# Self attention of a decoder block: head norms spread by DMA with Newton steps on GpSimd, output bias added by GpSimd, and the difference product placed behind the job of its slot

**Trace summary.** The page is one execution under the profiler, slowest core; times in us unless marked ns, Lnnn a source line. Parts: engine busy times, 40 slices in busy tenths (PEclk is TensorE's granted clock), DMA queues, the critical chain, the costliest instruction groups (busy, mean ns, idle before and its releaser), DMA issues.

```text
span 1933.7 us, 23848 instructions
## 1 busy us (share of the span) xinstructions
PE 1639.7 (85%) x6816; PEld 694.9 (36%) x6816; DVE 1085.4 (56%) x2117; ACT 935.1 (48%) x1211; POOL 402.4 (21%) x643
## 2 busy tenths in 40 slices
PE   3288999999999999955888988888898688899999
PEld 1022232323232322321233333333343245557666
DVE  3166776667676767644877777777777100131220
ACT  1177777677777676700455554555555400022221
POOL 2203122222222121026342514425320000000000
PEclk9598999999999999966889989999999889989999
DMA  3303030303030302013423333233221066400000
GB/s 135 71 1 71 1 72 1 72 0 71 0 72 0 71 15 57 1 56 108 122 69 101 95 95 90 78 98 90 75 84 36 20 144 161 110 11 11 22 22 22
DMA packets 91351, 117.39 MB, mean 61 GB/s; under 512 B 8417, under 2 KB 82722, under 8 KB 89986
## 3 DMA queue, kind: packets, MB, share of 16 engines
q1 hardware_dynamic: 86146, 105.92, 20.3%
q10 hardware_dynamic: 5120, 10.49, 2.2%
HBM read 82.43 MB, written 33.95 MB: 60 GB/s over the span
## 4 chain that ended last, share of the span: by engine, by line
PE 66%; DVE 8%; DMA 7%; issue 6%; POOL 4%; ACT 4%; SPq 4%; DVEq 0%; ACTq 0%; POOLq 0%
PE psum L532 10%; PE psum L632 6%; PE psum L773 6%; PE psum L782 6%; PE psum L658 6%; PE psum L644 5%; PE psum L522 3%; PE psum L498 3%; PE psum L622 3%; PE psum L545 3%; PE psum L513 3%; DMA heads<-scr_k 2%; PE psum L609 2%; DMA sq<-in_b 2%; DVE mx L1344 2%
## 5 line engine op out<-in xcount | busy, mean ns | idle before, releaser
L1245 DVE SCALAR_TENSOR_TENSOR SS<-psum,cs,G 128x512 f32<-128x512 f32 x512 | 358.6, 746 | 250.8 <-PE psum L545 174.8
L1344 DVE TENSOR_REDUCE mx<-psum 128x1 f32<-128x512 f32 x512 | 334.4, 687 | 112.7 <-PE psum L632 108.9
L904 ACT ACTIVATE PP<-psum 128x1024 f32<-128x1024 f32 x256 | 259.6, 1020 | 216.2 <-PE psum L644 199.6
L826 ACT ACTIVATE PP<-SS 128x1024 f32<-128x1024 f32 x256 | 270.3, 1056 | 80.0 <-DVE SS L1245 78.0
L532 PE MATMUL psum<-PP,v 128*64 128x512 f32 x1024 | 289.6, 646 | 2.5 <-ACT PP L826 0.8
L632 PE MATMUL psum<-heads 96*128 96x512 bf16 x512 | 194.8, 414 | 56.7 <-DVE mx L1344 53.3
L820 ACT ACTIVATE G<-psum,cs 128x512 f32<-128x512 f32 x256 | 175.0, 683 | 124.9 <-PE psum L522 115.5
L522 PE MATMUL psum<-heads 128*128 128x512 f16 x256 | 104.2, 407 | 83.6 <-DMA heads<-scr_k 41.7
L644 PE MATMUL psum<-heads 99*128 99x512 bf16 x508 | 160.3, 399 | 13.1 <-issue 11.4
L658 PE MATMUL psum<-PP,vx 128*32 128x512 f32 x1024 | 142.8, 631 | 5.2 <-ACT PP L904 5.2
L632 PEld LDWEIGHTS psum<-heads 96*128 96x128 bf16 x512 | 51.0, 100 | 242.9 <-DVE mx L1344 194.2
(11 more groups left out here) (189 smaller groups left out, 2084.8 us busy)
## 6 DMA issues: line engine op xcount, KB each, us to landing
scr_xk<-part SPq DMA_DIRECT2D x96, 128.0 KB
heads<-scr_xk SPq DMA_DIRECT2D x32, 384.0 KB, 4.1
heads<-scr_q SPq DMA_DIRECT2D x32, 256.0 KB, 6.1
heads<-scr_k SPq DMA_DIRECT2D x32, 256.0 KB, 6.8
v<-in_mask SPq DMA_DIRECT2D x8, 1024.0 KB, 4.9
scr_k<-part SPq DMA_DIRECT2D x48, 128.0 KB
scr_xq<-part SPq DMA_DIRECT2D x48, 128.0 KB
heads<-scr_xq SPq DMA_DIRECT2D x32, 192.0 KB, 2.9
```

What stands on the lines that cost most here:

```text
L826: nc.scalar.activation(PP[:, kb // 2, 2 * (kb % 2):2 * (kb % 2) + 2], SS[:, kb % 2], ACT.Exp).then_inc(exp_done, 1)
L904: nc.scalar.activation(PP[:, kb % 2, 2 * p:2 * p + 2], psum[:, 2 * p:2 * p + 2], ACT.Exp, scale=float(XD) ** -0.5).then_inc(xexp_done, 1)
L1245: vec.scalar_tensor_tensor(SS[:, kb % 2, half], PAIR[kb % 2][half][:], cs[:, half, h:h + 1], G[:, kb % 2], ALU.mult, (ALU.add, ALU.subtrac ...
L1344: vec.tensor_reduce(mx[:, i % NB, 4 * g + i // NB:4 * g + i // NB + 1], MAXB[i % 2], AX.X, ALU.max, negate=True).then_inc(m_done, 1)
```

**Starting point.**

| what | value |
|---|---|
| profiled execution, its own time | 1935.46 us |
| span of the profile | 1933.7 us, mean granted clock 0.923 |
| busy over the span | PE 1639.7 us, DVE 1085.4, ACT 935.1, POOL 402.4 |
| self attention, first to last difference product | 91.3 to 813.8 us |
| busy from 150 to 850 us | PE 635.7 us, DVE 476.9, ACT 490.9, POOL 141.7 |
| spreading products (L504), 150 to 850 us | 52 of 642 ns, 29.3 us in all |
| bias products (L516), same stretch | 64 of 462 ns, 24.3 us in all |
| reciprocal of the norms (L1262), DVE | 3352 ns each |
| square root (L852), ACT | 629 ns, and two table loads of 1283 ns |
| GpSimd product, 128x32 f32 (L1011) | 252 ns |
| TensorE idle until ACT's tanh (L522 row), 150 to 850 us | 35.9 us |

**Task.**

```python
q = (x @ Wq.T).reshape(b, n, H, 2, DH)   # H = 8, DH = 16; k alike, v has heads of 32
L1 = einsum(l2norm(q1), l2norm(k1)) * cos_scale
L2 = einsum(l2norm(q2), l2norm(k2)) * cos_scale
G  = tanh(delta_gain * (L1 - L2))
attn = softmax(L1 + G) - lambda_full * softmax(L2 - G)
y = attn @ v                              # then an RMS norm for each head
return y @ Wo.T + bo                      # added to x
# l2norm(t) = t / max(norm(t), 1e-6)
```

**Modification.** The sums of squares no longer go through reciprocal, square root and spreading products. Instead the sync queue writes them to DRAM, reads them back as 128x128, GpSimd makes the inverse square root of them by three Newton steps (the `rsqrt` that it also uses for the layer norm), the queue writes the result to DRAM and reads it back into `sq`, each row repeated for the 16 rows of its head. `parts` waits for all four of these reads. The output bias is added to the residual by GpSimd in one 128x1024 operation for each batch, and no longer by products with a row of ones. The job list has 22 jobs instead of 26. On TensorE the difference product of the next slot comes behind the values and the job of the slot.

```diff
 SELF_JOBS = (
     (0, "xT", 0), (1, "xT", 1), (2, "head", 7), (3, "q", 0), (4, "q", 1), (5, "k", 0), (6, "head", 0), (7, "k", 1),
-    (8, "ss", 0), (9, "v", 0), (10, "head", 1), (11, "ss", 1), (12, "v", 1), (14, "head", 2), (16, "sx", 0),
-    (17, "sx", 1), (18, "head", 3), (19, "sx", 2), (20, "sx", 3), (21, "yT", 0), (22, "head", 4), (23, "yT", 1),
-    (25, "o", 0), (26, "head", 5), (27, "o", 1), (30, "head", 6))
-NEXT, BEFORE = {"xT", "q", "k", "ss", "sx", "v"}, {("head", 7), ("yT", 0), ("yT", 1), ("o", 0), ("o", 1)}
-SQRT_SLOT = 13
...
+        newton = mbias[:].rearrange("p t s -> p (t s)").bitcast(F32)[:, 0:3 * P].rearrange("p (a s) -> p a s", a=3)
+        norm2, inverse, scratch = newton[:, 0], newton[:, 1], newton[:, 2]
...
+            def spread_norms(n, jobs):
+                k, count = jobs.of["ss", 1][2:]
+                sp.wait_ge(job_read[k], 1 + count)
+                for j in range(4):
+                    sp.dma_start(scr_n[0, H * j:H * j + H], norm[32 * j:32 * j + H]).then_inc(norm_written, 16)
+                sp.wait_ge(norm_written, at(n, 64, 64))
+                sp.dma_start(norm2, scr_n[0].rearrange("r (a s) -> (r a) s", a=4)).then_inc(norm_read, 16)
+                sp.wait_ge(inverse_ready, n + 1)
+                sp.dma_start(scr_n[1].rearrange("r (a s) -> (r a) s", a=4), inverse).then_inc(inverse_written, 16)
+                sp.wait_ge(inverse_written, at(n, 16, 16))
+                for j in range(4):
+                    sp.dma_start(sq[:, j], scr_n[1, H * j:H * j + H].rearrange("g (o s) -> g o s", o=1
+                                                                              ).broadcast_to([H, DH, S])
+                                 ).then_inc(spread_ready, 16)
             def spread_heads(n, par):
 
                 if not isinstance(n, int) or n:
                     sp.wait_ge(heads_ready, at(n, 128, 0))
+                    if not isinstance(n, int):
+                        sp.wait_ge(l_ps, n * TILES * 2 - TILES * 2)
...
+            ahead, first, middle, last, behind = schedule(SELF_JOBS, BEFORE)
+            spread_norms(0, ahead)
             spread_heads(0, 0)
+            spread_norms(1, first)
             spread_heads(1, 1)
             with sp.Fori(0, B // 2 - 1) as bb:
                 for par in range(2):
-                    sp.wait_ge(l_ps, (2 * bb + par + 1) * TILES * 2)
+                    spread_norms(2 * bb + 2 + par, middle(2 * bb + 1 + par))
                     spread_heads(2 * bb + 2 + par, par)
...
-                elif kind == "sx" and i == 0:
-                    pe.wait_ge(norm_ready, n + 1)
...
-                elif kind == "sx":
-                    r = slice(32 * i, 32 * i + 32)
-                    last = nc.tensor.matmul(o, spread16[r], norm[r], start=True, stop=True)
...
-                                                    start=(c == 0), stop=(c == KC - 1 and kind == "v"))
-                        if kind == "o":
-                            last = nc.tensor.matmul(ot, ones_row[:], bo_row[:], start=False, stop=True)
...
                         nc.tensor.matmul(PAIR[kb % 2][half][:], heads[r, 2 * par + 1, h, kb * P:(kb + 1) * P],
                                          heads[r, 2 * par, h, :], start=True, stop=True).then_inc(l_ps, 1)
-                    if t + 1 < TILES:
-                        difference(T, par, t + 1)
-                    elif more:
-                        pe.wait_ge(heads_ready, at(b, 128, 256))
-                        difference(T + TILES, 1 - par, 0)
                     if t >= LAG:
                         self_values(T, b, par, t - LAG)
                     elif before:
@@ -556,6 +567,11 @@
                     if t in jobs.slot:
                         job = jobs.slot[t]
                         self_job(job, jobs, *job_sequence(job, b, par))
+                    if t + 1 < TILES:
+                        difference(T, par, t + 1)
+                    elif more:
+                        pe.wait_ge(heads_ready, at(b, 128, 256))
+                        difference(T + TILES, 1 - par, 0)
...
-                elif kind == "sx":
-                    ins = nc.scalar.activation(sq[:, i], JOB[k], ACT.Copy)
...
-            def norms(jobs):
-                act.wait_ge(job_read[jobs.of["ss", 1][2]], 1 + jobs.of["ss", 1][3])
-                nc.scalar.activation(norm, norm, ACT.Sqrt, scale=HAT ** 2).then_inc(norm_ready, 1)
...
-            def parts(n, jobs):
+            def inverse_norms(n):
+                pool.wait_ge(norm_read, at(n, 16, 16))
+                if not isinstance(n, int) or n:
+                    pool.wait_ge(inverse_written, at(n, 16, 0))
+                link(nc.gpsimd.nop())
+                rsqrt(inverse, norm2, scratch)
+                nc.gpsimd.nop().then_inc(inverse_ready, 1)
+            def add_bias(n):
+                pool.wait_ge(xn_ready, at(n, NB, NB))
+                xb = xs[:, bass.ds(n, 1)].rearrange("p o t d -> p (o t) d")
+                nc.gpsimd.tensor_tensor(xb, xb, bo_all[:].rearrange("p (o d) -> p o d", o=1).broadcast_to([P, NB, D]),
+                                        ALU.add).then_inc(bias_added, 1)
+            def parts(n):
+                pool.wait_ge(spread_ready, at(n, 64, 64))
                 if not isinstance(n, int) or n:
                     pool.wait_ge(scr_written, at(n, 160, 0))
                 for j in range(4):
-                    pool.wait_ge(job_read[jobs.of["sx", j][2]], 1 + jobs.of["sx", j][3])
                     link(nc.gpsimd.tensor_tensor(raw[:, j], raw[:, j], sq[:, j], ALU.mult))
                     link(nc.gpsimd.tensor_copy(part16[:, 0, j], raw[:, j]))
...
                     rms_norm(b - 1, 1 - par)
-                    parts(b + 1, middle(b))
+                    add_bias(b)
+                    inverse_norms(b + 1)
+                    parts(b + 1)
                     deviations(b + 2)
...
-                    ins = vec.tensor_scalar(norm[r], JOB[k][r], COS_EPS ** 2, None, ALU.max)
-                    if i:
-                        link(ins)
-                        ins = vec.reciprocal(norm, norm)
-                    ins.then_inc(job_read[k], 1)
+                    if i == 0 and (not isinstance(n, int) or n):
+                        dve.wait_ge(norm_written, at(n, 64, 0))
+                    vec.tensor_scalar(norm[r], JOB[k][r], COS_EPS ** 2, HAT ** -2, ALU.max, ALU.mult
+                                      ).then_inc(job_read[k], 1)
                 elif kind == "head":
                     finish_head(i, JOB[k], job_read[k], count, par)
                 else:
+                    dve.wait_ge(bias_added, n + 1)
                     xb = xs[:, bass.ds(n, 1), 2 * i:2 * i + 2].rearrange("p o t d -> p (o t d)")
                     vec.tensor_tensor(xb, JOB[k], xb, ALU.add).then_inc(job_read[k], 1)
```

More of the change, by code:

```diff
@@ L56 @@
     (0, "xT", 0), (1, "xT", 1), (2, "head", 7), (3, "q", 0), (4, "q", 1), (5, "k", 0), (6, "head", 0), (7, "k", 1),
[3 rows of a table removed]
-NEXT, BEFORE = {"xT", "q", "k", "ss", "sx", "v"}, {("head", 7), ("yT", 0), ("yT", 1), ("o", 0), ("o", 1)}
-SQRT_SLOT = 13
+    (8, "ss", 0), (9, "v", 0), (10, "head", 1), (11, "ss", 1), (13, "v", 1), (14, "head", 2), (15, "yT", 0),
+    (17, "yT", 1), (18, "head", 3), (20, "o", 0), (22, "head", 4), (23, "o", 1), (26, "head", 5), (30, "head", 6))
+NEXT, BEFORE = {"xT", "q", "k", "ss", "v"}, {("head", 7), ("yT", 0), ("yT", 1), ("o", 0), ("o", 1)}
 class Jobs:
@@ L151, in build @@
     scr_k = nc.dram_tensor("scr_k", (H, 2, 3, DH, S), F16, kind="Internal").ap()
+    scr_n = nc.dram_tensor("scr_n", (2, 4 * H, S), F32, kind="Internal").ap()
     scr_xq = nc.dram_tensor("scr_xq", (XH, 3, XD, S), BF16, kind="Internal").ap()
@@ L175, in build @@
         sub = sb("sub", [P, 1])
-        bo_row = sb("bo_row", [1, D])
-        cst = sb("cst", [P, 2 * P + 32])
-        ident, spread16, gather16 = cst[:, 0:P], cst[:, P:2 * P], cst[:, 2 * P:2 * P + 32]
+        bo_all = sb("bo_all", [P, D])
+        cst = sb("cst", [P, P + 32])
+        ident, gather16 = cst[:, 0:P], cst[:, P:P + 32]
         ones_row = sb("ones_row", [1, P])
@@ L260, in build @@
             "s_const", "s_x", "s_step", "s_ptan", "s_pexp", "s_par"))
-        stats_ready, rstd_ready, xn_ready, sq_ready, norm_ready, parts_ready = (sem(n) for n in (
-            "stats_ready", "rstd_ready", "xn_ready", "sq_ready", "norm_ready", "parts_ready"))
+        stats_ready, rstd_ready, xn_ready, sq_ready, parts_ready = (sem(n) for n in (
+            "stats_ready", "rstd_ready", "xn_ready", "sq_ready", "parts_ready"))
         scr_written, heads_ready = sem("scr_written"), sem("heads_ready")
+        norm_written, norm_read, inverse_ready, inverse_written, spread_ready, bias_added = (sem(n) for n in (
+            "norm_written", "norm_read", "inverse_ready", "inverse_written", "spread_ready", "bias_added"))
         job_ps = [sem("job_ps0"), sem("job_ps1")]
@@ L311, in _ @@
             n_const = 0
```

(29 more changed lines are left out.)

**Estimate beforehand.** It took the chain from the sums of squares to the heads to bound each turn: 20 us over seven turns, 10 for the clock, 6 at the start, less 5 in the last turn; 1937 + 31 = 1968 us, range 1940 to 1996.

**Effect.** The edit cost 1.9% of the run time.

The changed kernel takes 1973.1 us, the median of four runs (1972.51 to 1980.31), beside 1938.13 us for the kernel before, measured with it (1935.47 to 1942.34). The ratio is 1.0187, with a 95% interval from 1.0157 to 1.0217: 35 us slower. The spans of the two profiled executions are 1933.7 and 1970.8 us, 37.1 us apart.

The account below looks back on a forecast made before the run.

Parts of the forecast that it names:

- The turn ends when the heads are there, not when TensorE is done: Self attention turns: the chain from sums of squares to heads has about 1 us of slack in 91.6 us.
- The norm path gets longer by 3 to 7 us a turn: Second sum to first scaling: 16.9 us before, 20 to 24 us after, by four transfers in sequence and thirteen Newton steps.
- strongest way to a faster kernel: Small transfers under 2 us each, turn 2 us shorter by the difference product's place: 1922 us; faster in all 0.13.
- Scaling is faster by 1.4 us, since all four inputs come at once: First scaling to heads: before, parts end at 535.1 us, 1.4 us of that a stall.
- TensorE then idles about 12 us at each turn's end: End of each self attention turn: TensorE waits about 12 us for the later heads.
- The start adds 6 us: Ahead of the first turn: the chain is exposed there too and adds about 6 us.
- The lower clock behind TensorE's idle time costs 1 to 2 us a turn, 10 us in all: After the idle time at each turn's end: a lower clock may cost 1 to 2 us more, 10 us in all.
- The place of the difference product: TensorE's slots: no cost in the sum; in the faster case it feeds the jobs before the sums sooner.
- The last turn gives back 5 us: Last turn of the self attention: 5 us shorter, taken off the sum.
- TensorE's savings can't shorten the turn, as all but the bias products lie behind the sums: Each turn: spreading products (4 us), bias (2.5 us) and square root stall (6 us) go, but the heads set the end.
- 79 us of a turn held by TensorE alone: Self attention turn: near 79 us if only TensorE's work, after the savings, held it.

**Why the prediction was right, and where it was wrong.**

The prediction was 1968 us with a range of 1940 to 1996 us, slower with 0.80; the kernel took 1973.1 us. A turn is the self attention of one batch, in 32 slots. It opens with the difference product that waits for q and k of its batch (the heads), which were projected, squared, summed and scaled in the turn before.

- **The turn ends when the heads are there, not when TensorE is done. Right.** This is the main cause of the outcome: the chain from the opening difference product by the sums, the norms and the scaling to the heads sets the start and seven of eight turns, and the change lengthened it. TensorE lost 80 us of busy time, and its wait for the heads grew from 41.7 to 137.4 us. With a single Newton step, 3.85 us less chain a turn, a turn shortened by 3.9 us; with the norm path left out, one run took 1881.5 us.
- **The norm path gets longer by 3 to 7 us a turn. Right.** From the second sum to the first scaling it takes 21.5 us instead of 17.6: +3.9 us. Its terms were off in both directions. In one turn the three small transfers took 2.5 us (four writes of 16 KB, with their issues), 1.9 and 1.6 us to the next step, at or below the low end of the estimate of 2.5 to 3.7 us each, and the thirteen Newton operations 6.1 us as against 7. The repeated read of 1 MB took 8.3 us from issue to first use, above the 5 to 7 of the estimate. The prediction's strongest way to a faster kernel was that the small transfers land in under 2 us each. The two of 64 KB did, in 1.5 and 1.7 us, and the turn got no shorter. The Trainium skill, in "DMA: Bandwidth & Descriptors", section on the anatomy of one DMA, puts the fixed cost of a transfer at about 2 us for another issuing path, most of it the wait until the write is confirmed; the 1.5 and 1.7 us here, from the sync queue's issue, lie a little under it.
- **Scaling is faster by 1.4 us, since all four inputs come at once. Right.** First scaling to next opening went from 36.7 to 35.4 us.
- **TensorE then idles about 12 us at each turn's end. Right.** It waited 11.0 to 13.0 us there.
- **The start adds 6 us. Mis-sized.** It added 13.4 us. In the prologue the old path took only 7.5 us from the sum to the first scaling, as its steps did not have to wait for slots of the attention, and the new one takes 21.6 us. The 16.9 us that this took inside a turn was no measure for it.
- **The lower clock behind TensorE's idle time costs 1 to 2 us a turn, 10 us in all. Right for a turn, too high as a difference.** Behind an idle time of 12.8 us the granted clock was 0.50 (1.2 GHz) for 4 us and 0.98 in the next 3 us. With the product put back in its old place, the last six of the seven turns open so and take 39.3 us in the mean from opening to sums, where the three turns of before that have the full clock and no other delay take 37.6 us: 1.7 us a turn. The sum took it for granted that before loses nothing here. But three other turns of before lost 1.6 to 4.5 us, two of them with 3.4 and 4.9 us at 1.2 GHz. Between the means of all turns (38.9 and 38.6 us) only 0.3 us is left, 2 us in seven turns.
- **The place of the difference product. Missed.** The prediction counted nothing for it, and named it as a way to a faster kernel. It cost 15 us: with the product put back, the kernel took 1957.7 us. The values of each head wait about 1 us for ScalarE's copy of the accumulator, which stands behind the tanh, which waits for the late product: 70.7 us of waits in all, where before the values waited 2.5 us for anything. With the copy put ahead of the tanh and the product left late, the kernel took 1947.4 us and these waits fell to 19.1 us. Three of a turn's eight lie ahead of the sums, and so in the chain.
- **The last turn gives back 5 us. Right.** It gave back 5.4 us, as no new heads hold its end.
- **TensorE's savings can't shorten the turn, as all but the bias products lie behind the sums. Right in what follows, wrong in one word.** The bias products lie behind the sums too: moved to GpSimd alone, they gained nothing (1941.6 us, 0.3% more than before). The 79 us of a turn held by TensorE alone were not reached either. With the norm path left out, TensorE was busy for 76 to 79 us a turn, but all turns after the first took 84 to 89 us.

That the total came within 5 us is luck in part, because errors met. The clock's 10 us were 8 too high as a difference. The start was 7 us too low and the placement 15 us. On the other side, with the product in its old place the last turn gives back 8.7 us and not 5, and the rest of the program, which the change does not touch, was 3.9 us shorter in the profiled execution, for no reason that the runs show. Up to the last turn, the norm path adds 13.4 us at the start and 2.6 us (3.9 less 1.3) in each of seven turns, 32 us in all, as against 14 us for the placement. Over the whole kernel the two are closer: with the product in its old place the change cost 1.1%, or 22 us, and the placement on top of it 15 us, each uncertain by 9 to 10 us.

**What to carry to other kernels.**

Before taking work off the busiest engine, find the chain that ends each turn and how much slack it has: here TensorE was busy 91% of the time, and a chain beside it had about 1 us of slack in a turn of 92 us, so 80 us of saved work turned into waiting. A trip through DRAM and a slower engine is cheap only where the result is not on that chain; ask the same question of the prologue by itself, where steps that are hidden later stand bare. Where a clock can fall, compare turns with the same clock before comparing means: here the mean hid a cost of 1.7 us a turn. When a product is moved in one engine's program, follow who waits in order behind its reader: another result in the same queue, here a copy of 0.6 us, can be held up by it.

**What the runs showed of the hardware.**

- Work taken off the busiest engine can leave the time as it is: with only the bias products moved from TensorE to GpSimd (24.3 us of them from 150 to 850 us), the kernel took 1941.6 us, 0.3% more than before.
- TensorE's granted clock fell to 0.50 (1.2 GHz) while the engine waited 11 to 19 us for the heads, and stayed there for 3 to 6 us of work behind the wait. That made the way from opening to sums 1.7 us longer. Around a wait of 4.5 us at the square root it was at 1.2 GHz for 3.4 to 6.8 us in each turn of before. With only the bias products moved to GpSimd, it was there for 17.1 us in two turns of seven, and these took 99.2 us instead of about 92.
- A small transfer (64 KB) to or from DRAM by the sync queue landed in 1.5 to 1.7 us; four reads of 256 KB, issued over 2.5 us, took 8.3 us from first issue to the first use (448.97 to 457.29 us).
- GpSimd on 128x128 f32: 0.40 to 0.46 us for a product of two tensors, 0.30 us with constants, beside 0.25 and 0.22 us at a fourth of the columns.
- ScalarE's change of tables for the square root took 1283 ns each way and left TensorE idle for 4.5 us in a turn of before. The Trainium skill, "ScalarE: Activation LUTs", section "What ACT_TABLE_LOAD costs", has the same 1283 ns. That section adds a drain of about 1380 ns to each switch, which this trace does not show: ScalarE's exponential ends at 510.15 us, the load begins at 510.17 us, and the square root at 511.46 us. The changed kernel has no square root in the turn and waits longer for the heads instead.
